# Full-height contraction for two small matmuls: b2 (2 rows) and the sum of ln_b (8 rows)

## The diff under test

The rows that are contracted over grow from 2 (b2) and 8 (ln_b) to 128 in both operands; the added rows are zero in one or both. GpSimd writes the zeros during set-up. The products' columns and their number stay.

```diff
-        b2_rows = sb("b2_rows", [2, EXPERTS, D], f32r)
+        b2_rows = sb("b2_rows", [P, EXPERTS, D], f32r)
...
-        ones = sb("ones", [2, P])
+        ones = sb("ones", [P, P])
...
-        ones_r = sb("ones_r", [2, P], f32r)
+        ones_r = sb("ones_r", [P, P], f32r)
...
-        ln_bG = sb("ln_bG", [EXPERTS, BATCH, D])
+        ln_bG = sb("ln_bG", [P, BATCH, D])
...
-        wexpT = sb("wexpT", [EXPERTS, STEP])
+        wexpT = sb("wexpT", [P, STEP])
...
             sp.wait_ge(set_b2, 1)
+            sp.wait_ge(pad_s, 1)
...
-            g.memset(ones[:, :], 1.0)
+            g.memset(ones[:, :], 0.0).then_inc(ones_s, 1)
+            pool.wait_ge(ones_s, 1)
+            g.memset(ones[0:2, :], 1.0)
...
             pool.wait_ge(set_pool, 2)
+            g.memset(b2_rows[:, :, :].bitcast(fp32), 0.0)
+            g.memset(ln_bG[:, :, :], 0.0)
+            g.memset(wexpT[:, :], 0.0).then_inc(pad_s, 1)
+            pool.wait_ge(pad_s, 1)
...
-                g.tensor_tensor(ln_bG[:, b, :], ln_b[:, :], gates[0:EXPERTS, b, 1, :], ALU.mult).then_inc(lng_s, 1)
+                g.tensor_tensor(ln_bG[0:EXPERTS, b, :], ln_b[:, :], gates[0:EXPERTS, b, 1, :], ALU.mult).then_inc(lng_s, 1)
...
-                v.tensor_copy(wexpT[:, :], M[0:EXPERTS, 0:STEP]).then_inc(wT_out, 1)
+                if f == 0:
+                    dve.wait_ge(pad_s, 1)
+                v.tensor_copy(wexpT[0:EXPERTS, :], M[0:EXPERTS, 0:STEP]).then_inc(wT_out, 1)
```

More of the change, by code:

```diff
@@ L161, in build @@
         b2_moved = sem("b2_moved")
+        ones_s, pad_s = sem("ones_s"), sem("pad_s")
         set_pool, set_act, set_pe = sem("set_pool"), sem("set_act"), sem("set_pe")
```

## The computation

```python
wE = jnp.sum(ew[None, :, :] * mask, axis=-1)                   # weights of the experts, 0 for 6 of 8
h = gelu(jnp.einsum('td,edf->etf', xt, w1) + b1[:, None, :])
o = jnp.einsum('etf,efd->etd', h, w2) + b2[:, None, :]
y = _layernorm(xt[None, :, :] + o, ln_g[:, None, :], ln_b[:, None, :])
out = jnp.einsum('et,etd->td', wE, y)
...
x = x + gb * out
```

## Where the time went without the edit

| | before |
|---|---|
| time, median of 3 runs (lowest, highest) | 306.78 us (305.35, 306.83) |
| profiled execution: its time, its span | 306.58 us, 304.6 us |
| TensorE matmuls: busy, share | 271.8 us, 89% |
| VectorE, ScalarE, GpSimd: share | 61%, 52%, 44% |
| mean granted TensorE clock | 0.951 |
| chain of waits: TensorE, VectorE, ScalarE, GpSimd | 71%, 14%, 6%, 4% |
| GpSimd's zeroing of `v_bd`, 128x2304 fp32 | 2.01 us, from 1.10 us |
| end of GpSimd's set-up; start of its first statistic | 3.89 us; 5.50 us |

### Its profile

How to read it: one execution, slowest core, us unless ns; L and a number is a source line. 1 busy time by engine, 2 the same in 40 slices (tenths; PEclk the granted TensorE clock), 3 DMA queues, 4 the chain that set the end, 5 groups by cost and what they waited for, 6 DMA issues and landing times.

```text
span 304.6 us, 7790 instructions
## 1 busy us (share of the span) xinstructions
PE 271.8 (89%) x3069; PEld 222.7 (73%) x3069; DVE 185.7 (61%) x570; ACT 159.9 (52%) x419; POOL 134.6 (44%) x245
## 2 busy tenths in 40 slices
PE   7989329999999999999999999999999999998980
PEld 4666219787788778877978778877887798777860
DVE  2548951586666656676568656765765665546066
ACT  1244501854566465755495348546673657545650
POOL 5040760126850546334732556164605461347256
PEclk9998855999979999999999999999999999999996
DMA  7910000000000000000000000000000000000000
GB/s 208 366 44 2 1 1 2 0 2 3 2 1 19 1 2 2 17 3 2 3 17 2 2 2 17 0 8 0 2 17 2 2 2 18 3 2 0 19 0 17
DMA packets 5651, 6.22 MB, mean 20 GB/s; under 512 B 336, under 2 KB 5104, under 8 KB 5360
## 3 DMA queue, kind: packets, MB, share of 16 engines
q1 hardware_dynamic: 5616, 5.74, 5.8%
HBM read 4.68 MB, written 1.05 MB: 19 GB/s over the span
## 4 chain that ended last, share of the span: by engine, by line
PE 71%; DVE 14%; ACT 6%; POOL 4%; issue 3%; DMA 1%; POOLq 0%; ACTq 0%; DVEq 0%
PE z L988 14%; PE score L946 10%; PE turns L839 6%; PE probT_bank L958 4%; ACT hid L471 4%; PE turns L841 4%; PE turns L840 4%; PE z L1009 3%; PE misc L971 3%; DVE xn L556 3%; PE turns L899 2%; PE misc L1031 2%; POOL rstd L331 2%; PE z L1008 2%; PE z L1007 2%
## 5 line engine op out<-in xcount | busy, mean ns | idle before, releaser
L471 ACT ACTIVATE hid<-turns,pack_ffn 128x256 f32<-128x256 f32 x128 | 50.7, 473 | 45.2 <-PE turns L841 45.2
L988 PE MATMUL z<-w,hid 128*128 128x128 f32 x480 | 65.4, 284 | 0.0
L988 PEld LDWEIGHTS z<-w,hid 128*128 128x128 f32 x480 | 57.0, 191 | 7.9 <-issue 7.3
L314 POOL TENSOR_TENSOR ypart<-ypart 128x256 f32<-128x256 f32 (+1 forms) x60 | 36.0, 600 | 20.7 <-DVE ypart L644 17.7
L839 PE MATMUL turns<-h_hi,w_hi 128*128 128x256 f32 x128 | 40.9, 320 | 3.7 <-ACT hid L471 3.1
L300 POOL TENSOR_SCALAR zvar<-zss 128x4 f32<-128x4 f32 x32 | 8.6, 270 | 78.8 <-DVE zss L630 69.3
L644 DVE SCALAR_TENSOR_TENSOR ypart<-z,zcoef,ln_gG 128x128 f32<-128x128 f32 x120 | 33.5, 342 | 11.8 <-POOL zcoef L305 11.8
L840 PE MATMUL turns<-h_lo,w_hi 128*128 128x256 f32 x128 | 37.0, 289 | 0.0
L841 PE MATMUL turns<-h_hi,w_lo 128*128 128x256 f32 x128 | 37.0, 289 | 0.0
L301 POOL TENSOR_TENSOR zrstd<-zvar,mhalf 128x4 f32<-128x4 f32 x32 | 32.4, 1014 | 2.7
L946 PEld LDWEIGHTS score<-kT,q_st 32*128 32x128 f32 x512 | 33.2, 198 | 0.4
(11 more groups left out here) (138 smaller groups left out, 459.7 us busy)
## 6 DMA issues: line engine op xcount, KB each, us to landing
w<-in_w SPq DMA_DIRECT2D x2, 1024.0 KB
out_x<-yout SPq DMA_DIRECT2D x8, 128.0 KB, 1.8
x_tokens<-in_x SPq DMA_DIRECT2D x1, 896.0 KB, 7.4
ln_g<-in_ln_g SPq DMA_DIRECT2D x1, 512.0 KB
pack_mod<-in_pack_mod SPq DMA_DIRECT2D x1, 385.0 KB, 3.0
pack_proj<-in_pack_proj SPq DMA_DIRECT2D x1, 193.0 KB, 5.0
pack_att<-in_pack_att SPq DMA_DIRECT2D x1, 130.5 KB, 4.9
x_tokens<-in_x SPq DMA_DIRECT2D x1, 128.0 KB, 2.9
```

The source lines that it names most:

```text
L314: cf.link(g.tensor_tensor(ypart[:, tt, at:at + n, :], ypart[:, tt, at:at + n, :], ypart[:, tt, at + n:at + 2 * n, :], ALU.add))
L471: last = a.activation(hid[:, e, c, :], U[(e + 1) % 2][:, c * STEP:(c + 1) * STEP], ACT.Gelu, bias=b1[:, e, c:c + 1])
L988: last = mm(z_bank(f, q)[:, e * D:(e + 1) * D], hid[:, ee, c, tt * P:(tt + 1) * P], w2[:, ee * CH + c, :], start=False, stop=e == HALF - 1 ...
```

## Timing with the edit

Faster: a run takes 2.7% less time than it did.

| | before | after |
|---|---|---|
| median, from lowest to highest (4 runs each) | 306.54 us, 305.35 to 306.83 | 297.94 us, 297.76 to 298.38 |
| ratio, 95% interval | | 0.9732, 0.9697 to 0.9767 |
| span of the profiled execution | 304.6 us | 295.8 us |
| TensorE matmuls, busy | 271.8 us | 258.1 us |
| TensorE's share of the chain of waits | 71% | 56% |

The account below looks back on a forecast made before the run. TensorE was taken to bound the kernel (71% of the chain of waits). Gains of 8.4 us (b2) and 2.4 us (ln_b), together 10.8, less 1.2 us for waits and a later set-up, gave 306.8 - 9.3 = 297.5 us, range 294.5 to 302.5.

Parts of the forecast that it names:

- The price of a b2 product, 0.38 us: Experts' second linear layer: entering the 2-row b2 product costs about 0.18 us, leaving it 0.20 us; the change removes both.
- The rival reading: What follows b2 starts late as fp32 behind fp32r, so the exit price stays: about 302 us; no chance of its own.
- 22 of the 32 b2 products on the path: b2 line's 9.1 us of the chain at 0.42 us each; 22 x 0.38 = 8.4 us gained, the others run during waits.
- The ln_b sum, 0.34 us each time, 2.4 us in all: 8-row ln_b sum and the two passes behind it: height-change price of 0.34 us, 7 times, 2.4 us gained.
- 1.2 us taken off for waits that an earlier TensorE will meet: Deduction from the gain: an earlier TensorE will wait for ScalarE and VectorE, 1.2 us.
- GpSimd's longer set-up, 1.5 us of zeroing and 0.3 us later to the first statistic: Set-up: GpSimd zeroes some 1,500 more columns, about 1.5 us; its first statistic could start 0.3 us later.

## Review

### Why the prediction was right

**The main cause.** The change took 306.54 us to 297.94 us because TensorE no longer changes the height of the array in use (the rows over which a product contracts) at the b2 products and the ln_b sums, and most of the gain comes from the b2 products. Before, the 2-row product added 0.42 us to the chain where a full-height product of the same 512 columns adds 0.23 us, and the w2 passes behind it took 0.20 us more than the same passes take now (1.98 against 1.78 us). With the padding kept but the products put back to 2 and 8 rows the kernel took 306.77 us; with b2 alone at full height 298.81 us. With 64 rows in both it took 306.34 us and with 65 rows 297.50 us. With the 2-row product issued twice the second one added 0.23 us, so what costs is the switch and not the short product. This is shown for 2, 8, 64 and 65 rows among full-height neighbours. It also fits that the w2 passes behind the 32-row products of the attention scores, which the change leaves alone, still take 0.20 us more than others (1.09 against 0.89 us for 8).

The Trainium skill, "TensorEngine Tiling (Array Packing)", sections Tiling Modes and Key Properties, lists tilings of 128, 64 and 32 rows and says that changing the tiling mode, not just the tile, drains TensorE. The trace agrees: 64 rows pay and 65 do not, and 0.36 us of idle time stood before the short product's weight load, which started 0.07 us before the end of the product ahead of it, where a full-height one starts 0.38 us before it. The Trainium skill gives no price for it there; here it is 0.19 us in and 0.20 us out.

Point by point:

- *The price of a b2 product, 0.38 us, read from the trace of the kernel before.* Right: 0.39 us measured, 0.19 on entering and 0.20 on leaving. The rival reading, that the w2 passes start late because fp32 follows fp32r, is out: the operand types stayed and the 0.20 us went.
- *22 of the 32 b2 products on the path, by the line's 3% of the chain of waits.* The picture held, though 3% is a rounded share: it is 3.2%, which makes 23. Of the four products in a step one stands before TensorE's wait for the second norm, the one between attention and experts. That wait grew from 7.0 to 9.7 us over the kernel, so the gain of that product was lost. The other three are worth 1.17 us a step.
- *The ln_b sum, 0.34 us each time, 2.4 us in all.* Right alone: with only that product at full height the steps fell from 32.25 to 31.92 us and the kernel to a ratio of 0.9937 (0.9887 to 0.9988), 1.9 us less. As a term of the sum it was too large: beside the b2 part the runs show no shorter step for it (31.05 to 31.29 us with it, 31.00 to 31.34 us without). Two prices on one path were added as if no other engine ran close behind it.
- *1.2 us taken off for waits that an earlier TensorE will meet.* The right sign, and too small. A step should have become shorter by 1.17 + 0.33 = 1.50 us and became shorter by 0.96 to 1.19 us, by 32.25 less 31.29 and 31.06. About 0.12 us went at the ln_b sum, which started 0.06 us after VectorE's copy of the weights had ended. The rest went at the third `down` of the step (a `down` is the second linear layer for four experts and 128 tokens, its output being z), which waits for VectorE to have scaled the first z. The products ahead of it start 0.98 us earlier in the step than before; its own first product gave back 0.18 us of that in a step of 31.05 us, and 0.43 us in one of 31.29 us. VectorE in turn had used up its slack: its wait for the ln_b sum fell from 1.06 to 0.29 us, and it then waited for GpSimd's coefficients.
- *GpSimd's longer set-up, 1.5 us of zeroing and 0.3 us later to the first statistic.* The 1,536 columns more come to 1.34 us by the row that was cited (2.01 us for 2,304), not 1.5; the set-up ended 1.78 us later (5.67 us instead of 3.89). The first statistic started at 5.77 us instead of 5.50 us, as estimated. The first output projection nevertheless began 1.1 us earlier in the profiled execution. That isn't the change's doing: with the padding alone it began at 38.93 us, with 65 rows at 38.93 us and with 64 rows at 37.35 us, whereas the times of these kernels go by the height. The trace after had a granted clock of 1.00 (2.4 GHz) from 16 to 32 us, where the trace before had 0.89 to 0.90. What made the clock differ there was not tried.
- *The time.* 297.5 us was forecast and 297.94 us measured, well inside the range of 294.5 to 302.5 us. The price and its cause were right; that the time came out within 0.5 us is in part luck, for things that the sum didn't have partly cancelled. The waits took back more than the allowance. The last step with its tail, which the sum didn't treat apart, became shorter by 1.67 us from the last output projection to the end (33.32 to 31.65 us); it has five b2 products, one of them before the wait for the second norm, and one ln_b sum. In the profiled executions, which differ by 8.8 us, 1.1 us is the early front. Against it the seventh step met a dip of the granted clock (mean 0.95, where it had 1.00 before) and became 0.36 us longer, 31.76 for 31.40 us, although its products were spared the same price. The traces with b2 alone at full height and with 65 rows have a seventh step of 31.76 us at 0.95 as well, and with 64 rows it took 31.42 us. No run tests why the clock dips there.

### What to carry to other kernels

A product that contracts over few rows between full-height ones costs about 0.4 us here beyond its columns (0.39 us with 2 rows, as much with 64), half of it charged to the product that follows. Zeros up to 65 or 128 rows took that away and cost only set-up, which alone showed no change of the time (306.77 us); two short products issued next to each other paid it once. Compare the ends of equal passes on both sides of such a product before reckoning, and look for the engine whose slack the gain will use up: here VectorE had about 1 us a step, and the second of the two paddings found it gone.

### What the runs showed of the hardware that was not expected

- The step between 64 and 65 rows is abrupt: the b2 product and the 16 w2 passes behind it add 0.42 and 1.98 us at 64 rows, as at 2 rows. At 65 rows the product adds 0.24 us and 8 passes 0.89 us, against 0.23 and 0.89 us at 128 (1.09 us for 8 passes behind 2 rows).
- Zero rows cost nothing in the product: 0.23 us for 512 columns on the chain at 128 rows, and 0.23 us for the second of two 2-row products. The Trainium skill, "TensorE: Matmul & The Clock Gate", in its closing table on small-K matmuls, says that a single product over 32 rows takes the same time as one over 128. The repeated 2-row product agrees (no run timed one of 32 rows alone); the first one after a change of height does not, with 0.42 us.
